# One gated feed-forward kernel on one core: the first product copied into the second PSUM bank and added onto by TensorE

## The chip, the core and the metric

The kernel runs on one core of one Trainium2 chip. The engines are TensorE (PE), VectorE (DVE), ScalarE (ACT), GpSimd (POOL) and SyncE (SP, which issues the loads). The metric is device microseconds of one execution, the median of several runs.

## What is computed

The input is 1024 tokens of 512 features, all fp32. A Mamba-2 block with RMS norms comes first, then two gated feed-forward layers, each followed by an addition and a layer norm:

```python
mlp = silu(h2 @ gate_w.T) * (h2 @ up_w.T) @ down_w.T      # 1792 inner features
...
up = xt @ W_up.T                                          # 1376 inner features
gate = jax.nn.silu(xt @ W_gate.T)
y = gate * up @ W_down.T
```

The change touches only how `gate` and `up` of these two layers are formed.

## The kernel before

**Two stretches.** The Mamba block and the first four feature tiles of the MLP (first token half) fill the first 185 us. Then a loop runs over "units" 2 to 25 (`PLAIN = 2`, `UNITS = 26`). A unit is one pair of 128-feature tiles of gate and up, for one half of the tokens (512). There are four stages: units 2 to 6 (MLP, first half), 7 to 13 (MLP, second half), 14 to 19 (second layer, first half) and 20 to 25. `s` is the stage and `k` the unit's place in it. Units 19 and 25 are narrow: one feature tile instead of two (`WIDTH`).

**Seven products instead of eight.** Gate and up of a unit are a 2 by 2 block product (gate and up against the two halves of 512 features, for two groups of 256 tokens). It is done by Winograd's form of Strassen's scheme, with seven products of half the size and sums around them. POOL forms the four sums of weight blocks (`weight_sums`, S1 to S4, into `pair_raw`), DVE the four sums of token blocks (`token_sums`, once per stage, into `xt`). Each factor is split into a rounded part and the rest (`_hi` by ACT, `_lo` by DVE), and every product is three matmuls, so that a full unit's product is 12 matmuls of 256 columns. The results gather in three PSUM banks, named here with what is in them:

- `B_1`: product 1, then product 2 added on. This is the gate of the first token group, and ACT takes its silu (`silu_first`).
- `B_2`: product 6, then 7, then 4 added on.
- `B_3`: product 5, then product 3 added on.

Product 1 belongs in the sums of `B_2` too. ACT copies it to SBUF (`p1s`), and DVE adds it in every time that a partial sum of `B_2` is read. So DVE has five sums with a bank operand in a unit: `sum_u2` (after product 6), `sum_u3` (after product 7), `sum_c22` (`B_3` + u3), `sum_c21` (after product 4) and `sum_c12` (`B_3` after product 3, + u2). `gate` multiplies both gates and ups in one instruction of 1024 elements, `g_round` (ACT) and `g_rest` (DVE) split the result, and `down` multiplies it with the down weights into four banks: 24 matmuls of 512 columns.

**The order is written by hand.** Each engine runs its own list in order, and semaphores tie the lists together. PE's order in unit u is: products 1, 6, 5, 2, 7, then `down(u - 1)`, then products 4 and 3. Its waits: product 6 waits for `sum_c21` of the unit before (it overwrites `B_2`), product 5 for `sum_c12` of the unit before, product 7 for `sum_u2` and the rest of S3, S4 (`sums_rest(u, 1)`), `down(u - 1)` for `g_rest(u - 1)`, product 4 for `sum_u3`, product 3 for `sum_c22`. `down_round(u)` on ACT and `down_rest(u)` on DVE split the next down weights. They wait for the end of `down(u - 1)`, since there is one buffer.

**Work that comes only in some units**, all of it on DVE between `sums_rest(u + 1, 0)` and `down_rest(u)`: the four `join` at k = 0 (bank + residual), the four `moments` at k = 1 (mean and variance), `ln_lo` at k = 2 and 3, `token_sums` at k = 3 and 4 with `rest_t` at k = 4. Units 3 and 4 do the token sums of the second stage. In units with k = 2 and 3 of stages 1 and 2, PE transposes the normed rows (`ln_t`), and ACT scales (`ln_apply`) and rounds them (`ln_hi`).

**Loads.** SP loads the four weight blocks of unit u + 2 into the one buffer `raw` when both parts of unit u + 1 are split (`raw_rest(u + 1, 0)` and `(u + 1, 1)`) and POOL has made its sums of it.

## Time and profile before

| what | us |
| --- | --- |
| median of 3 runs (lowest to highest) | 589.62 (588.08 to 591.49) |
| the profiled execution | 587.64 |
| its span, first to last instruction | 585.9 |
| of that the units, to the end of the last `down` | 185.2 to 577.2 |
| mean granted TensorE clock | 0.982 |

The profile is of one execution, with its own time of 587.64 us: 1.7 us more than its span, and 2.0 us under the median. Line numbers are those of the kernel before. A duration is that of one instruction from its start to its end. PE's matmuls overlap, so their pitch is read from the starts. "<-issue" names no releaser. It stands where an instruction ahead in the sequencer did the waiting.

### The profile page before, as it was taken

How to read it: one execution, taken by the hardware profiler on the slowest of the kernel's cores; microseconds unless marked ns; L12 is line 12 of the kernel's file. 1: busy time of each engine (PE TensorE's matmuls, PEld its weight loads, DVE VectorE, ACT ScalarE, POOL GpSimd, SP SyncE). 2: the span in 40 equal slices, each digit the busy share in tenths (PEclk: the TensorE clock that was granted, in tenths of full speed). 3: DMA queues.
4: the chain of work that ended last, by engine and by line, in shares of the span. 5: the costliest groups of instructions: out<-in, count | busy, mean ns of one | idle time of the engine just before them, and what ended most of it. 6: DMA issues, size and time to landing. Idle time of an engine off the chain costs nothing. (4 is left out here: it accounts for less than half of the span.)

```text
span 585.9 us, 8848 instructions
## 1 busy us (share of the span) xinstructions
PE 539.7 (92%) x3280; PEld 470.6 (80%) x3280; DVE 469.9 (80%) x581; ACT 313.9 (54%) x474; POOL 302.9 (52%) x295
## 2 busy tenths in 40 slices
PE   5998998998999998999999999998999888999983
PEld 4886676775788997899889888997898778889972
DVE  4695797678677789988888989768879988888765
ACT  4686766654645544454466545444665454454532
POOL 5589575456250455545484255544843554594413
PEclk8899999899999999999999999999999989999998
DMA  7323201300302311232222202233222022222501
GB/s 257 122 73 109 89 37 36 109 1 0 126 19 84 115 64 65 107 109 109 109 109 108 95 19 104 107 109 109 110 109 79 30 91 107 109 109 109 198 0 72
DMA packets 13722, 53.01 MB, mean 90 GB/s; under 512 B 2160, under 2 KB 2160, under 8 KB 10608
## 3 DMA queue, kind: packets, MB, share of 16 engines
q1 hardware_dynamic: 13680, 52.46, 24.9%
q8 instruction: 26, 0.43, 0.3%
q14 instruction: 16, 0.13, 0.1%
HBM read 50.35 MB, written 2.10 MB: 90 GB/s over the span
## 5 line engine op out<-in xcount | busy, mean ns | idle before, releaser
L469 POOL TENSOR_TENSOR pair_raw<-raw 128x512 f32<-128x512 f32 x24 | 41.3, 1722 | 185.8 <-DMA raw<-in_units 185.8
L536 PE MATMUL bank<-t_hi,pair_hi 128*128 128x256 f32 x276 | 80.1, 290 | 17.5 <-issue 9.9
L1417 DVE TENSOR_TENSOR pair_lo<-pair_raw,pair_hi 128x1024 fp32r<-128x1024 f32 x48 | 80.9, 1685 | 3.0 <-ACT pair_hi L1073 2.3
L1073 ACT ACTIVATE pair_hi<-pair_raw 128x1024 fp32r<-128x1024 f32 x48 | 50.9, 1062 | 57.8 <-POOL pair_raw L471 39.1
L536 PE MATMUL bank<-act_hi,pair_hi 128*128 128x512 f32 (+1 forms) x216 | 78.2, 362 | 0.7 <-ACT dt_row L907 0.5
L536 PE MATMUL bank<-down_hi,g_hl 128*128 128x512 f32 x196 | 77.5, 396 | 0.6 <-DVE g_hl L1464 0.5
L537 PE MATMUL bank<-down_lo,g_hl 128*128 128x512 f32 x196 | 77.3, 394 | 0.0
L538 PE MATMUL bank<-down_hi,g_hl 128*128 128x512 f32 x196 | 77.2, 394 | 0.0
L538 PE MATMUL bank<-t_hi,pair_lo 128*128 128x256 f32 x276 | 77.2, 280 | 0.0
L537 PE MATMUL bank<-t_lo,pair_hi 128*128 128x256 f32 x276 | 77.0, 279 | 0.0
L537 PE MATMUL bank<-act_lo,pair_hi 128*128 128x512 f32 (+1 forms) x216 | 75.1, 348 | 0.0
L538 PE MATMUL bank<-act_hi,pair_lo 128*128 128x512 f32 (+1 forms) x216 | 75.0, 347 | 0.0
L536 PEld LDWEIGHTS bank<-t_hi,pair_hi 128*128 128x128 f32 x276 | 51.8, 188 | 22.1 <-issue 11.5
L1409 DVE TENSOR_TENSOR raw_lo<-raw,raw_hi 128x1024 fp32r<-128x1024 f32 (+1 forms) x48 | 54.4, 1134 | 0.7 <-ACT raw_hi L1061 0.7
L475 POOL TENSOR_TENSOR pair_raw<-raw,pair_raw 128x512 f32<-128x512 f32 x24 | 54.5, 2272 | 0.0
L537 PEld LDWEIGHTS bank<-t_lo,pair_hi 128*128 128x128 f32 x276 | 52.1, 189 | 0.0
L538 PEld LDWEIGHTS bank<-t_hi,pair_lo 128*128 128x128 f32 x276 | 51.9, 188 | 0.0
L536 PE MATMUL bank<-act_hi,raw_hi 128*128 128x256 f32 x184 | 51.6, 280 | 0.0
L537 PE MATMUL bank<-act_lo,raw_hi 128*128 128x256 f32 x184 | 51.3, 279 | 0.0
L538 PE MATMUL bank<-act_hi,raw_lo 128*128 128x256 f32 x184 | 51.3, 279 | 0.0
L1018 ACT ACTIVATE down_hi<-down_raw 128x1024 fp32r<-128x1024 f32 (+1 forms) x23 | 24.0, 1043 | 50.4 <-PE bank L538 50.4
L473 POOL TENSOR_TENSOR pair_raw<-raw 128x512 f32<-128x512 f32 x24 | 48.8, 2034 | 1.2 <-DVE pair_lo L1234 1.2
(177 smaller groups left out, 1429.4 us busy)
## 6 DMA issues: line engine op xcount, KB each, us to landing
raw<-in_units SPq DMA_DIRECT2D x24, 1024.0 KB, 4.8
down_raw<-in_downs SPq DMA_DIRECT2D x22, 512.0 KB, 5.7
pair_raw<-in_pairs SPq DMA_DIRECT2D x16, 512.0 KB, 3.3
resid<-in_x SPq DMA_DIRECT2D x8, 256.0 KB, 6.0
down_raw<-in_firsts_w SPq DMA_DIRECT2D x8, 256.0 KB, 3.6
out<-resid SPq DMA_DIRECT2D x8, 256.0 KB, 4.6
ln_b<-in_ln SPq DMA_DIRECT2D x2, 256.0 KB, 5.1
down_raw<-in_downs SPq DMA_DIRECT2D x1, 256.0 KB, 5.1
```

Of the source, the lines that this page charges most:

```text
L469: pool.tensor_tensor(total(S1), block(raw, A21), block(raw, A22), ALU.add).then_inc(sums, 1)
L473: pool.tensor_tensor(total(S3), block(raw, A11), block(raw, A21), ALU.subtract).then_inc(sums, 1)
L475: pool.tensor_tensor(total(S4), block(raw, A12), total(S2), ALU.subtract).then_inc(sums, 1)
L536: pe.matmul(dst, w_hi, m_hi, start=start, stop=False, skip_group_check=shared)
L537: pe.matmul(dst, w_hi, m_lo, start=False, stop=False, skip_group_check=shared)
L538: return pe.matmul(dst, w_lo, m_hi, start=False, stop=stop, skip_group_check=shared)
L1018: act.activation(down_of(u)[1], down_of(u)[0], ACT.Copy).then_inc(dhi, 1)
L1073: act.activation(pair_hi[:, part, :, :, :].rearrange("p j k f -> p (j k f)"), pair_raw[:, part, :, :, :].rearrange("p j k f -> p (j k f)") ...
L1409: dve.tensor_tensor(raw_lo[:, blocks, :, :, :].rearrange("p s f k q -> p (s f k q)"), raw[:, blocks, :, :, :].rearrange("p s f k q -> p (s ...
L1417: dve.tensor_tensor(pair_lo[:, part, :, :, :].rearrange("p j k f -> p (j k f)"), pair_raw[:, part, :, :, :].rearrange("p j k f -> p (j k f)"),
```

## The change

ACT copies product 1 from `B_1` into `B_2` (`p1_copy`), and product 6 is added onto it (`first` is now False), as 7 and 4 are. `B_2` then holds u2, u3 and c21 as such. `p1s` and `u3s` are gone. ACT copies u2 out of `B_2` (`u2_copy`) and product 5 out of `B_3` into `cu` (`p5_copy`). DVE keeps two sums: `sum_c22` (`B_2` + the copied product 5) and `sum_c12`. `sum_u2`, `sum_u3` and `sum_c21` are gone. `gate` is in two parts of 512 elements: `gate_first` multiplies straight out of `B_2`, `gate_second` in SBUF.

PE's order becomes 1, 5, 6, 2, 7, `down(u - 1)`, 3, 4. Product 5 waits for `sum_c12` of the unit before, product 6 for `p1_copy`, which waits for `gate_first` of the unit before, and product 7 for `u2_copy` and `sums_rest(u, 1)`. `p5_copy` waits for `g_rest` of the unit before, since it writes `cu`. Block A22 of the raw weights gets a second buffer (`a22_hi`, `a22_lo`, in the place of `p1s` and `u3s`), so that `round_raw(u + 1, 1)` and `raw_rest(u + 1, 1)` move ahead of `down_round(u)` and `down_rest(u)`. `rest_t` of k = 5 moves behind `sum_c22`, and three of the four `ln_apply` stand together.

```diff
         t1_hi = sb("t1_hi", [P, KT, HT], F32R)
         t1_lo = sb("t1_lo", [P, KT, HT], F32R)
 
-        p1s = sb("p1s", [P, 2 * QT])
+        a22_hi = sb("a22_hi", [P, 2, 2, P], F32R)
         u2s = sb("u2s", [P, 2 * QT])
-        u3s = sb("u3s", [P, 2 * QT])
+        a22_lo = sb("a22_lo", [P, 2, 2, P], F32R)
         sg = sb("sg", [P, 2, 2 * QT])
...
+        def raw_split(u, part):
+
+            if part == 0:
+                return raw_hi[:, A11:A22, :, :, :], raw_lo[:, A11:A22, :, :, :]
+            if u % 2:
+                return [t.rearrange("p (s f) k q -> p s f k q", s=1) for t in (a22_hi[:, :, :, :], a22_lo[:, :, :, :])]
+            return raw_hi[:, A22:A21, :, :, :], raw_lo[:, A22:A21, :, :, :]
 
...
 
@@ -758,39 +769,36 @@
                 if u == PLAIN:
                     pe.wait_ge(silu_rdy, STEPS)
                 wait(pe, silu1_rdy, u - PLAIN)
-                product(u, B_1, raw_hl, A11, act_hi[:, half, :, :], act_lo[:, half, :, :], 0, 0, True).then_inc(p1_ps, 1)
-
-            def product6(u, half):
+                product(u, B_1, raw_hl(u), A11, act_hi[:, half, :, :], act_lo[:, half, :, :], 0, 0, True).then_inc(p1_ps, 1)
+
+            def product5(u, half):
                 pe.wait_ge(sum_lo_s[0], u - PLAIN + 1)
-                if u == PLAIN:
-                    pe.wait_ge(gated_rdy, STEPS)
-                wait(pe, c21_rdy, u - PLAIN)
-                pe.wait_ge(t_lo_s, 2 * (STAGE_OF[u] + 1))
-                product(u, B_2, sum_hl, S2, t_hi[half], t_lo[half], 2, 1, True).then_inc(p6_ps, 1)
...
-            def product5(u, half):
                 wait(pe, c12_rdy, u - PLAIN)
                 if u == PLAIN:
                     pe.wait_ge(h2t_lo, NCH)
+                pe.wait_ge(t_lo_s, 2 * (STAGE_OF[u] + 1))
                 product(u, B_3, sum_hl, S1, t_hi[half], t_lo[half], 0, 0, True).then_inc(p5_ps, 1)
+
+            def product6(u, half):
+
+                pe.wait_ge(p1_rdy, u - PLAIN + 1)
+                product(u, B_2, sum_hl, S2, t_hi[half], t_lo[half], 2, 1, False).then_inc(p6_ps, 1)
+
+            def product2(u, half):
+                product(u, B_1, raw_hl(u), A12, act_hi[:, half, :, :], act_lo[:, half, :, :], 2, 0, False).then_inc(p2_ps, 1)
 
             def product7(u, half):
                 pe.wait_ge(sum_lo_s[1], u - PLAIN + 1)
                 pe.wait_ge(u2_rdy, u - PLAIN + 1)
                 product(u, B_2, sum_hl, S3, t_hi[half], t_lo[half], 0, 1, False).then_inc(p7_ps, 1)
...
-            def product2(u, half):
-                pe.wait_ge(p1_rdy, u - PLAIN + 1)
-                product(u, B_1, raw_hl, A12, act_hi[:, half, :, :], act_lo[:, half, :, :], 2, 0, False).then_inc(p2_ps, 1)
-
-            def product4(u, half):
-                pe.wait_ge(u3_rdy, u - PLAIN + 1)
-                pe.wait_ge(raw_lo_s[1], u - PLAIN + 1)
-                product(u, B_2, raw_hl, A22, t_hi[half], t_lo[half], 2, 0, False).then_inc(p4_ps, 1)
-
             def product3(u, half):
                 pe.wait_ge(c22_rdy, u - PLAIN + 1)
                 product(u, B_3, sum_hl, S4, act_hi[:, half, :, :], act_lo[:, half, :, :], 2, 1, False).then_inc(p3_ps, 1)
+
+            def product4(u, half):
+                pe.wait_ge(raw_lo_s[1], u - PLAIN + 1)
+                product(u, B_2, raw_hl(u), A22, t_hi[half], t_lo[half], 2, 0, False).then_inc(p4_ps, 1)
...
                 product1(u, half)
+                product5(u, half)
                 product6(u, half)
-                product5(u, half)
                 product2(u, half)
...
             down(UNITS - 2, CPH // 2, CPH)
             down(UNITS - 1, 0, CPH)
 
@@ -997,7 +1005,7 @@
                 elif n == 1:
                     act.wait_ge(o_ps, NCH)
                 else:
...
@@ -1021,15 +1029,33 @@
 
                 cols = slice(0, WIDTH[u] * QT)
                 act.wait_ge(p1_ps, u - PLAIN + 1)
-                wait(act, c21_rdy, u - PLAIN)
-                act.activation(p1s[:, cols], B_1[:, cols], ACT.Copy).then_inc(p1_rdy, 1)
+                if u == PLAIN:
+                    act.wait_ge(gated_rdy, STEPS)
+                wait(act, g1_rdy, u - PLAIN)
+                act.activation(B_2[:, cols], B_1[:, cols], ACT.Copy).then_inc(p1_rdy, 1)
+
+            def u2_copy(u):
+
+                cols = slice(0, WIDTH[u] * QT)
+                act.wait_ge(p6_ps, u - PLAIN + 1)
+                wait(act, c12_rdy, u - PLAIN)
+                act.activation(u2s[:, cols], B_2[:, cols], ACT.Copy).then_inc(u2_rdy, 1)
+
+            def p5_copy(u):
+
+                cols = slice(0, WIDTH[u] * QT)
+                act.wait_ge(p5_ps, u - PLAIN + 1)
+                if u == PLAIN:
+                    act.wait_ge(gated_lo, STEPS)
+                wait(act, g_lo_s, u - PLAIN)
+                act.activation(cu[:, 1, cols], B_3[:, cols], ACT.Copy).then_inc(p5_rdy, 1)
...
@@ -1039,7 +1065,8 @@
 
             def g_round(u):
 
-                act.wait_ge(g_rdy, u - PLAIN + 1)
+                act.wait_ge(g1_rdy, u - PLAIN + 1)
+                act.wait_ge(g2_rdy, u - PLAIN + 1)
...
@@ -1197,25 +1225,25 @@
                     g_round(u - 1)
                 if s and k == 2:
                     ln_apply(s - 1, 0)
-                    ln_apply(s - 1, 1)
+                u2_copy(u)
...
                 silu_first(u)
                 if ln and k in (2, 3):
                     ln_hi(s - 1, 2 * k - 4)
+                if ln and k in (4, 5):
+                    round_t(s + 1, k - 4)
                 if more:
                     round_raw(u + 1, 0)
                     round_sums(u + 1, 0)
+                    round_raw(u + 1, 1)
                 if s and k == 2:
-                    ln_apply(s - 1, 2)
-                    ln_apply(s - 1, 3)
+                    for i in range(1, CPH):
+                        ln_apply(s - 1, i)
                 down_round(u)
                 if ln and k in (2, 3):
                     ln_hi(s - 1, 2 * k - 3)
-                if more:
-                    round_raw(u + 1, 1)
             silu_second(UNITS - 1)
             g_round(UNITS - 1)
...
-            def sum_u2(u):
-
-                dve.wait_ge(p1_rdy, u - PLAIN + 1)
-                dve.wait_ge(p6_ps, u - PLAIN + 1)
-                wait(dve, c12_rdy, u - PLAIN)
-                dve.tensor_tensor(u2s[:, cols(u)], B_2[:, cols(u)], p1s[:, cols(u)], ALU.add).then_inc(u2_rdy, 1)
-
-            def sum_u3(u):
+            def sum_c22(u):
+
+                dve.wait_ge(p5_rdy, u - PLAIN + 1)
                 dve.wait_ge(p7_ps, u - PLAIN + 1)
-                wait(dve, c22_rdy, u - PLAIN)
-                dve.tensor_tensor(u3s[:, cols(u)], B_2[:, cols(u)], p1s[:, cols(u)], ALU.add).then_inc(u3_rdy, 1)
-
-            def sum_c22(u):
-                dve.wait_ge(p5_ps, u - PLAIN + 1)
-                dve.wait_ge(u3_rdy, u - PLAIN + 1)
-                if u == PLAIN:
-                    dve.wait_ge(gated_lo, STEPS)
-                wait(dve, g_lo_s, u - PLAIN)
-                dve.tensor_tensor(cu[:, 1, cols(u)], B_3[:, cols(u)], u3s[:, cols(u)], ALU.add).then_inc(c22_rdy, 1)
-
-            def sum_c21(u):
-                dve.wait_ge(p4_ps, u - PLAIN + 1)
-                dve.tensor_tensor(cu[:, 0, cols(u)], B_2[:, cols(u)], p1s[:, cols(u)], ALU.add).then_inc(c21_rdy, 1)
+                dve.tensor_tensor(cu[:, 1, cols(u)], B_2[:, cols(u)], cu[:, 1, cols(u)], ALU.add).then_inc(c22_rdy, 1)
 
             def sum_c12(u):
                 dve.wait_ge(p3_ps, u - PLAIN + 1)
                 dve.wait_ge(u2_rdy, u - PLAIN + 1)
-                wait(dve, g_rdy, u - PLAIN)
+                wait(dve, g2_rdy, u - PLAIN)
                 dve.tensor_tensor(sg[:, 1, cols(u)], B_3[:, cols(u)], u2s[:, cols(u)], ALU.add).then_inc(c12_rdy, 1)
 
-            def gate(u):
+            def gate_first(u):
                 dve.wait_ge(silu1_rdy, u - PLAIN + 1)
+                dve.wait_ge(p4_ps, u - PLAIN + 1)
+                wait(dve, g_lo_s, u - PLAIN)
+                dve.tensor_tensor(cu[:, 0, cols(u)], B_2[:, cols(u)], sg[:, 0, cols(u)], ALU.mult).then_inc(g1_rdy, 1)
+
+            def gate_second(u):
                 dve.wait_ge(silu2_rdy, u - PLAIN + 1)
-                dve.wait_ge(c21_rdy, u - PLAIN + 1)
-                dve.tensor_tensor(cu[:, :, cols(u)], cu[:, :, cols(u)], sg[:, :, cols(u)], ALU.mult).then_inc(g_rdy, 1)
+                dve.wait_ge(c22_rdy, u - PLAIN + 1)
+                dve.tensor_tensor(cu[:, 1, cols(u)], cu[:, 1, cols(u)], sg[:, 1, cols(u)], ALU.mult).then_inc(g2_rdy, 1)
...
+            sums_rest(PLAIN, 1)
...
                 if u > PLAIN:
-                    sum_c12(u - 1)
-                    gate(u - 1)
-                sum_u2(u)
-                sums_rest(u, 1)
-                if u > PLAIN:
+                    gate_first(u - 1)
+                    gate_second(u - 1)
+                    sums_rest(u, 1)
                     g_rest(u - 1)
                 if u == PLAIN + 3:
                     rest_t(1, 1)
-                if ln and k == 5:
-                    rest_t(s + 1, 1)
-                sum_u3(u)
                 sum_c22(u)
                 if more:
                     raw_rest(u + 1, 0)
                     sums_rest(u + 1, 0)
+                    raw_rest(u + 1, 1)
...
+                if ln and k == 5:
+                    rest_t(s + 1, 1)
                 down_rest(u)
-                sum_c21(u)
-                if more:
-                    raw_rest(u + 1, 1)
+                sum_c12(u)
```

**DVE, one wide unit without extra work**, from `sum_c12` of unit 23 to just ahead of `sum_c12` of unit 24. Before (`L1453` is `sum_c12`, `L1459` `gate`, `L1430` `sum_u2`, `L1464` `g_rest`, `L1435` `sum_u3`, `L1443` `sum_c22`, `L1447` `sum_c21`, `L1409` `raw_rest`, `L1417` `sums_rest`, `L1388` `down_rest`):

```order
L1453 TENSOR_TENSOR sg<-bank,u2s 128x512
L1459 TENSOR_TENSOR cu<-cu,sg 128x1024
L1430 TENSOR_TENSOR u2s<-bank,p1s 128x512
L1417 TENSOR_TENSOR pair_lo<-pair_raw,pair_hi 128x1024
L1464 TENSOR_TENSOR g_hl<-cu,g_hl 128x2x2x256
L1435 TENSOR_TENSOR u3s<-bank,p1s 128x512
L1443 TENSOR_TENSOR cu<-bank,u3s 128x512
L1409 TENSOR_TENSOR raw_lo<-raw,raw_hi 128x1024
L1417 TENSOR_TENSOR pair_lo<-pair_raw,pair_hi 128x1024
L1388 TENSOR_TENSOR down_lo<-down_raw,down_hi 128x1024
L1447 TENSOR_TENSOR cu<-bank,p1s 128x512
L1409 TENSOR_TENSOR raw_lo<-raw,raw_hi 128x512
```

Now, from `sum_c12` on (`L1464`; `L1470` and `L1475` are the two gates, `L1446` `sums_rest`, `L1480` `g_rest`, `L1458` `sum_c22`, `L1438` `raw_rest`, `L1416` `down_rest`):

```order
L1464 TENSOR_TENSOR sg<-bank,u2s 128x512
L1470 TENSOR_TENSOR cu<-bank,sg 128x512
L1475 TENSOR_TENSOR cu<-cu,sg 128x512
L1446 TENSOR_TENSOR pair_lo<-pair_raw,pair_hi 128x1024
L1480 TENSOR_TENSOR g_hl<-cu,g_hl 128x2x2x256
L1458 TENSOR_TENSOR cu<-bank,cu 128x512
L1438 TENSOR_TENSOR raw_lo<-raw,raw_hi 128x1024
L1446 TENSOR_TENSOR pair_lo<-pair_raw,pair_hi 128x1024
L1438 TENSOR_TENSOR a_lo<-raw,a_hi 128x512
L1416 TENSOR_TENSOR down_lo<-down_raw,down_hi 128x1024
```

Three sums are gone and one gate has become two. The short `raw_rest` (here into the second buffer, `a_lo`) has moved ahead of `down_rest`. The row behind each piece is the next `sum_c12`: before it came two rows behind `down_rest`, and now it comes right behind it.

**ACT, the same unit.** Before (`L1073` is `round_sums`, `L1038` `silu_second`, `L1025` `p1_copy`, `L1048` `g_round`, `L1033` `silu_first`, `L1061` `round_raw`, `L1018` `down_round`):

```order
L1073 ACTIVATE pair_hi<-pair_raw 128x1024
L1038 ACTIVATE sg<-sg 128x512
L1025 ACTIVATE p1s<-bank 128x512
L1048 ACTIVATE g_hl<-cu 128x2x2x256
L1033 ACTIVATE sg<-bank 128x512
L1061 ACTIVATE raw_hi<-raw 128x1024
L1073 ACTIVATE pair_hi<-pair_raw 128x1024
L1018 ACTIVATE down_hi<-down_raw 128x1024
L1061 ACTIVATE raw_hi<-raw 128x512
```

Now (`L1101` `round_sums`, `L1064` `silu_second`, `L1035` `p1_copy`, `L1075` `g_round`, `L1042` `u2_copy`, `L1051` `p5_copy`, `L1059` `silu_first`, `L1089` `round_raw`, `L1026` `down_round`):

```order
L1101 ACTIVATE pair_hi<-pair_raw 128x1024
L1064 ACTIVATE sg<-sg 128x512
L1035 ACTIVATE bank<-bank 128x512
L1075 ACTIVATE g_hl<-cu 128x2x2x256
L1042 ACTIVATE u2s<-bank 128x512
L1051 ACTIVATE cu<-bank 128x512
L1059 ACTIVATE sg<-bank 128x512
L1089 ACTIVATE raw_hi<-raw 128x1024
L1101 ACTIVATE pair_hi<-pair_raw 128x1024
L1089 ACTIVATE a_hi<-raw 128x512
L1026 ACTIVATE down_hi<-down_raw 128x1024
```

`p1_copy` writes a bank and keeps its place, two copies stand between `g_round` and `silu_first`, and the short `round_raw` is ahead of `down_round`.

## Rows read from the trace of the kernel before

**Rows 1.** The page, busy time, share of span and instructions of each engine.

```profile
PE 539.7 (92%) x3280; PEld 470.6 (80%) x3280; DVE 469.9 (80%) x581; ACT 313.9 (54%) x474; POOL 302.9 (52%) x295
```

**Rows 2.** Windows: start:end, us, busy (instructions) per engine, clock, DMA, GB/s.

```profile
185.20:577.20 392.00, 370.14 (x2529) 338.83 (x2527) 331.33 (x365) 197.29 (x247) 194.53 (x140) 1.00 0.26 96
...
544.90:560.20 15.30, 15.30 (x110) 14.34 (x110) 12.11 (x13) 7.55 (x9) 7.21 (x4) 1.00 0.57 190
```

**Rows 3.** Timeline, PE, unit 23: start, us, engine, line, operation [idle <-releaser].

```profile
536.64 0.40 PE L536 MATMUL bank<-down_hi,g_hl 128*128 128x512 f32 x1
...
542.10 0.28 PE L536 MATMUL bank<-t_hi,raw_hi 128*128 128x256 f32 x1
```

**Rows 4.** Groups of PE, units: busy us, mean ns, idle before <-releasers.

```profile
L536 PE MATMUL bank<-t_hi,pair_hi 128*128 128x256 f32 x276 | 80.1, 290 | 17.5 <-issue 9.9 <-DVE pair_lo L1417 7.1 <-DVE sg L1453 0.2
...
L543 PE MATMUL bank<-ident,resid 128*128 128x128 f32 x32 | 5.0, 280 | 3.3 <-DVE act_lo L1561 1.9 <-ACT resid L1081 1.3
```

**Rows 5.** Groups of DVE, forms apart, the same stretch.

```profile
L1417 DVE TENSOR_TENSOR pair_lo<-pair_raw,pair_hi 128x1024 fp32r<-128x1024 f32 x48 | 80.9, 1685 | 3.0 <-ACT pair_hi L1073 2.3
...
L1459 DVE TENSOR_TENSOR cu<-cu,sg 128x1024 f32<-128x1024 f32 x22 | 27.0, 1226 | 17.3 <-issue 17.3
...
L1435 DVE TENSOR_TENSOR u3s<-bank,p1s 128x512 f32<-128x512 f32 x22 | 15.2, 691 | 17.6 <-PE bank L538 17.4
...
L1447 DVE TENSOR_TENSOR cu<-bank,p1s 128x512 f32<-128x512 f32 x22 | 15.0, 681 | 0.0
L1453 DVE TENSOR_TENSOR sg<-bank,u2s 128x512 f32<-128x512 f32 x22 | 15.0, 680 | 0.0
...
L1548 DVE BATCH_NORM_STATS2 bn<-resid 128x6 f32<-128x512 f32 x14 | 9.4, 668 | 0.0
```

**Rows 6.** Groups of ACT, forms apart, the same stretch.

```profile
L1048 ACT ACTIVATE g_hl<-cu 128x1024 fp32r<-128x1024 f32 x22 | 23.4, 1063 | 20.1 <-DVE cu L1459 20.1
L1018 ACT ACTIVATE down_hi<-down_raw 128x1024 fp32r<-128x1024 f32 x22 | 23.4, 1062 | 47.3 <-PE bank L538 47.3
...
L1038 ACT ACTIVATE sg<-sg 128x512 f32<-128x512 f32 x22 | 13.9, 632 | 27.0 <-DVE sg L1453 26.8
...
L1025 ACT ACTIVATE p1s<-bank 128x512 f32<-128x512 f32 x22 | 12.8, 582 | 0.9 <-PE bank L538 0.9
```

**Rows 7.** Timeline, DVE and PE, end of unit 4 and start of unit 5.

```profile
228.26 1.52 DVE L1356 TENSOR_TENSOR xt<-xt 128x256 f32<-128x256 f32 x1
...
232.10 1.22 DVE L1388 TENSOR_TENSOR down_lo<-down_raw,down_hi 128x1024 fp32r<-128x1024 f32 x1
...
234.43 0.68 DVE L1453 TENSOR_TENSOR sg<-bank,u2s 128x512 f32<-128x512 f32 x1
...
234.02 0.36 PE L536 MATMUL bank<-t_hi,pair_hi 128*128 128x256 f32 x1 [1.27 <-issue]
```

**Rows 8.** Timeline, DVE and PE, product 7 of unit 4.

```profile
220.09 1.21 DVE L1417 TENSOR_TENSOR pair_lo<-pair_raw,pair_hi 128x1024 fp32r<-128x1024 f32 x1
...
221.36 0.39 PE L536 MATMUL bank<-t_hi,pair_hi 128*128 128x256 f32 x1 [0.77 <-DVE pair_lo L1417]
```

**Rows 9.** Timeline, SP, POOL and DVE, the weights of unit 5.

```profile
216.70 0.33 SPq L285 DMA_DIRECT2D raw<-in_units  x1
...
221.62 2.01 POOL L469 TENSOR_TENSOR pair_raw<-raw 128x512 f32<-128x512 f32 x1 [8.85 <-DMA raw<-in_units]
...
227.22 2.29 POOL L475 TENSOR_TENSOR pair_raw<-raw,pair_raw 128x512 f32<-128x512 f32 x1
...
226.13 2.21 DVE L1417 TENSOR_TENSOR pair_lo<-pair_raw,pair_hi 128x1024 fp32r<-128x1024 f32 x1
```

**Rows 10.** Timeline, PE, narrow unit 19, and the window of the half clock.

```profile
467.25 0.36 PE L536 MATMUL bank<-t_hi,pair_hi 128*128 128x256 f32 x1 [1.84 <-issue]
...
471.85 0.39 PE L536 MATMUL bank<-t_hi,pair_hi 128*128 128x256 f32 x1 [1.55 <-DVE pair_lo L1417]
...
473.10:476.50 3.40, 3.40 (x9) 2.63 (x10) 3.31 (x4) 0.74 (x2) 3.32 (x3) 0.52 0.01 2
```

46 lines of the change are left out of this document (25 added, 21 removed).

## The prediction

> **What bounds the kernel now.** I read the page first: PE is busy for 92% of the span and DVE for 80% [rows 1]. So PE sets the time and only its idle time can be won. The windows come next. The units take 392.0 us, and one unit without any stall takes 15.30 us for 7 products and one `down` [rows 2]. In the same unit `down` takes 542.10 - 536.64 = 5.46 us [rows 3], so a product has (15.30 - 5.46) / 7 = 1.41 us. That gives the stretch without stalls: 22 full units at 15.30, two narrow ones at half of that, the half-size `down` of the step ahead of the units 2.7, and eight groups of transposes, 3.5 (5.0 us busy [rows 4], overlapping their neighbours). The sum is 336.6 + 15.3 + 2.7 + 3.5 = 358.1 us. **33.9 us** of the 392.0 are stalls, what restarts cost, and slow clock. That is all that this change can win, since it touches nothing ahead of the units and nothing behind the last `down`.
>
> The groups of PE then show where: most idle time is in front of t_hi,pair_hi, the first matmul of product 6 or 7, released by "issue" or by the DVE's `pair_lo`, and 3.3 us are in front of the transposes [rows 4]. The timeline tells the two kinds apart. Product 6 of unit 5 waits 1.27 us until 234.02. DVE ran without a pause until `sum_c12` began at 234.43: token sums, `rest_t`, `down_rest` at 232.10, then `sum_c21`, which product 6 waits for [rows 7]. The other kind is product 7 of unit 4: 0.77 us, until `sums_rest` (220.09 + 1.21) is done, which stands behind `sum_u2`, and that waits for product 6 [rows 8]. So PE waits where DVE, in its fixed order, is behind. DVE is the second engine on the path, in the units with extra work above all.
>
> **What the change does to the engines' load.** DVE loses three sums, 0.691, about the same, and 0.681 us [rows 5]: 2.06 us a unit. The gate of 1.226 becomes two parts of some 0.69 (as `sum_c21`, bank and SBUF, or `sum_u3`): +0.15. Net -1.9 us of DVE a full unit, some 43 us over all units, nearly all beside PE's work. ACT gains two copies at 0.582 us as `p1_copy` has it [rows 6], +1.16 a unit. It is 54% busy [rows 1], so load is no matter, but places are. `p1_copy` now writes a bank. No row shows that. The nearest is the same copy into SBUF, 0.582, and the dearest ACT form of 512 elements here is 0.632 [rows 6]. I take 0.58, with 0.5 and 0.8 as ends. PE's matmul count stays.
>
> **The new chain in a unit without extra work.** Let 0 be the issue of the first matmul behind `down`. PE's plan is: product 3 to 1.41, product 4 to 2.83, product 1 of the next unit to 4.24, product 5 to 5.65, 6 to 7.06, 2 to 8.47, 7 to 9.88, `down` to 15.34. A result is there 0.15 later. Against it:
> - `down_round` starts at 0.15 and takes 1.06 [rows 6], `down_rest` 1.22 [rows 7], `sum_c12` 0.68 [rows 5]: done at 3.2. Product 5 needs it at 4.24.
> - `gate_first`: 3.9. `p1_copy` starts when product 1 is there, 4.4, and is done at 5.0. Product 6 needs it at 5.65. Slack 0.65, which also covers the upper end for the copy into the bank. So the new wait costs nothing as long as product 5 is its cover. Without that cover it would cost 0.75 a unit.
> - `silu_second` 0.63 from 3.3, `gate_second` to 4.7 (5.2 beside POOL), `sums_rest` to 5.9 (7.4). `g_round` 5.0 to 6.1, `u2_copy` 7.2 to 7.8. Product 7 needs both at 8.47. This stall goes: nothing on DVE waits for product 6 any more.
> - `g_rest`: 7.3 free, 9.6 if each step meets POOL. `down` needs it at 9.88.
> - `p5_copy` waits for `g_rest`, and ACT's queue behind it (`silu_first`, both `round_raw`, `round_sums`) waits too. So `round_raw` ends at about 11.9, `round_sums` 12.9, and DVE gets its two long rests and the short one done at about 15.0, with `down_rest` due at 16.5. No stall.
>
> **The weights.** Before, the load of unit 5's blocks was issued at 216.70, behind the short `raw_rest`. POOL began at 221.62 and ended at 229.51, and `sums_rest` took 2.21 us beside it, against 1.21 alone [rows 8, 9]. The end of `down` ahead of that load lies at about 212 (product 7 at 221.36 [rows 8], less its wait of 0.77 and six products of 1.41), so the issue came 4.6 behind it. With the short rest done at 15.0, the issue comes at about 0. POOL then starts near 5 (4.9 from issue to start, as here) and ends near 12, so `sums_rest(u + 1, 0)` costs 1.2 and not 2.2. The other side: `sums_rest(u, 1)` and `g_rest` now meet POOL, up to +1 us each, within the slack above. The row says that a DVE and a POOL instruction both last as long as the two together. The Trainium skill (SBUF — State Buffer, section "SBUF: two separate sides") calls this an exclusive lock, in which the loser waits for the other's whole instruction. By that rule a DVE step could wait for a full POOL instruction, 2.29 us, and the sum would be that of rival 2 below.
>
> **What is left in the units with extra work.** DVE's plan behind 15.0, with 1.22 + 0.68 for `down_rest` and `sum_c12` at the end, must be done at 15.34 + 4.24 = 19.6. So extra work up to 2.7 us is free.
> - Token sums and `rest_t` (units 4, 11, 18): 232.10 - 228.26 = 3.84 us [rows 7], of it about 1.1 beside POOL, so 2.8. ACT's `round_t` delays the rests by 1.0 more. Late by 1.2, three times: 3.6.
> - Moments (8, 15, 21): four times 0.668 [rows 5] with 0.18 each for the aggregate, 3.4 in all: late by 0.7 to 1.6, three times: 3.3.
> - k = 2 and 3 (9, 16; 10, 17): `ln_hi` stands ahead of the rests on ACT, and at k = 2 three `ln_apply` stand ahead of `down_round`. About 1.3 and 0.7 each: 4.0.
> - Joins (7, 14, 20) are bound to the end of `down`, and `down_rest` comes at its old place: 0.
> - The narrow units 19 and 25: products last 0.70, so the covers halve. Before, unit 19 lost 1.84 and 1.55 us in two waits, and then the clock fell to its lower level, 0.52 granted over 3.4 us [rows 10]. Now product 7 must wait for `sums_rest` and `u2_copy` behind the wide gate, and `down` for `g_rest`: some 2.2 each, 4.4.
> - When product 5 starts late, `g_rest` ends up to 0.75 late for `down`. 1.5 in all.
>
> The sum left is 16.8 us, so 33.9 - 16.8 = **17 us** go. The profiled execution had 587.64 us, so 570.6. It was 2.0 under the median of the runs, so I predict **572.5** for the median, 2.9% less.
>
> **Rivals.**
> 1. *Nearly every stall goes.* If the rests are ready by 14 instead of 15 (POOL never in DVE's way, `g_rest` at 7.3), the units with extra work lose under 0.5 us each, and 6 to 8 us are left. That gives 587.64 - 26 + 2 = 563.6. For it: a DVE with 43 us less to do. Against it: `p5_copy` ties ACT's queue to `g_rest`.
> 2. *The contention moves onto the chain.* `gate_second`, `sums_rest` and `g_rest` each wait for POOL, 2.29 us an instruction at worst [rows 9]. If they lose 3.2 us together, `g_rest` ends at 7.3 + 3.2 = 10.5 and `down` starts 0.6 late in each of 22 units, 13 us. That leaves a gain of 4: 585.5. It decides from the point where the three steps lose more than 2.5 us together. This is what the SBUF page's rule would give if the loser were always DVE. [Rows 9] has `sums_rest` losing 1.0 beside two POOL instructions, which speaks for less.
> 3. *The new wait in front of product 6 sets the pace: slower.* In the old kernel `sum_c12` of unit 4 ended at 234.43 + 0.68 = 235.1 [rows 7], 6.7 us behind the end of `down` (product 7 at 221.36 [rows 8], 1.5 and 5.46 later). If the rests don't come earlier, because the loads don't, product 5 waits for it in the units with extra work by 0.9 us more than product 6 did (8 us), and `gate_first` plus a copy of over 0.8 keep product 6 back by 0.7 in each full unit (15 us), against 7 us of product 7 stalls won. That is 587.6 + 16 + 2, about 605 at the worst and 597 in the middle. It decides once `p1_copy` ends later than 1.4 us behind product 1.
> 4. *No change*: the stalls at product 6 reappear at product 5 in the same size, and what product 7 wins goes to `down`. 588 to 591.
>
> **How the numbers follow.** The forecast has 0.5 (566 to 579), rival 1 0.2, rival 2 0.15, rival 4 0.07, rival 3 0.08. A measurement of this kernel can tell about 0.5% from no change, which is 3 us. A hundredth of rival 2's chance falls inside that, and all of rival 4's. So faster 0.84, same 0.08, slower 0.08. The range of 8 in 10 leaves out rivals 3 and 4 and a little of 1 and 2: 561 to 585.
>
> **What the profile would show.** Right: the units end some 17 us earlier. No DVE idle time waits for product 6, and PE's idle time in front of products 6 and 7 is under 5 us in the full units. The largest PE wait is for `sum_c12` in front of product 5, in the units with token sums, moments or `ln_apply`. `p1_copy` into the bank is at 0.5 to 0.65 us. POOL's sums start about 5 us behind the end of `down`, and `sums_rest(u + 1, 0)` is at 1.2 to 1.3 us. ACT idles in front of `p5_copy` until `g_rest`. Wrong: PE idle in front of `down` in most units (rival 2), in front of product 6 in most units (rival 3), or a copy into the bank of over 0.8 us.

## The result, and the profile after

| | before | after |
| --- | --- | --- |
| median (lowest to highest), us | 589.37 (588.08 to 591.49), 4 runs | 566.9 (565.57 to 568.3), 4 runs |
| profiled execution / its span, us | 587.64 / 585.9 | 568.3 / 566.6 |
| the units, first product to the end of the last `down`, us | 392.0 | 372.4 |
| of that over the 358.1 of a stretch without stalls | 33.9 | 14.3 |

The ratio of the medians is 0.9616, with a 95% interval of 0.9578 to 0.9653. The forecast was 572.5 in a range of 561 to 585. The kernel became faster as forecast, by 22.5 us instead of 17.

The page of the changed kernel, busy time per engine, answers to [rows 1]:

```profile
PE 535.7 (95%) x3280; PEld 470.3 (83%) x3280; DVE 435.1 (77%) x533; ACT 335.2 (59%) x522; POOL 286.6 (51%) x295
```

Its windows, columns as in [rows 2]: all units, and then one unit whose DVE also does the four `join`:

```profile
185.40:557.90 372.50, 364.94 (x2530) 337.62 (x2528) 295.27 (x317) 218.57 (x295) 178.40 (x140) 1.00 0.29 101
372.30:387.70 15.40, 15.40 (x111) 14.43 (x110) 12.85 (x15) 8.50 (x11) 7.04 (x4) 1.00 0.33 116
```

DVE has 36 us less to do in the units (331.3 to 295.3), ACT 21 more. PE is idle for 7.6 us of them, where it was idle for 21.9. The groups of PE show which idle time is left, answering to [rows 4]:

```profile
L544 PE MATMUL bank<-t_hi,pair_hi 128*128 128x256 f32 x276 | 78.7, 285 | 4.5 <-issue 2.1 <-DVE pair_lo L1446 2.0 <-ACT u2s L1042 0.2
```

In front of the products on `pair_hi` 17.5 us have become 4.5, over half of it at two places: the narrow unit 19, and unit 21. Read from the starts, the first matmul behind product 1 (product 6 before, 5 now) waited 9.8 us in the full units and waits 2.5. Product 7 waited 5.6 there and waits 0.6, the transposes waited 4.3 and wait 2.9, and `down` waited 0.2 and waits 0.3. The waits of the two narrow units fell from 6.8 to 3.7 us.

The groups of DVE, answering to [rows 5]:

```profile
L1446 DVE TENSOR_TENSOR pair_lo<-pair_raw,pair_hi 128x1024 fp32r<-128x1024 f32 x48 | 76.9, 1605 | 0.1
...
L1480 DVE TENSOR_TENSOR g_hl<-cu,g_hl 128x1024 fp32r<-128x1024 f32 x22 | 34.1, 1548 | 2.0 <-ACT g_hl L1075 1.8
...
L1475 DVE TENSOR_TENSOR cu<-cu,sg 128x512 f32<-128x512 f32 x22 | 22.4, 1018 | 1.8
L1458 DVE TENSOR_TENSOR cu<-bank,cu 128x512 f32<-128x512 f32 x22 | 15.2, 691 | 43.0 <-PE bank L546 41.6 <-ACT cu L1051 1.5
```

`sum_c22` (`L1458`) is where DVE now waits for PE: 41.6 us of idle time in front of it. That is DVE's reserve, one stretch per unit, and at this point DVE is no longer behind. `gate_second` (`L1475`) takes 1018 ns on average. It takes 690 where it doesn't meet POOL, and up to 1.84 us where it does.

The groups of ACT, answering to [rows 6]:

```profile
L1042 ACT ACTIVATE u2s<-bank 128x512 f32<-128x512 f32 x22 | 13.1, 595 | 18.7 <-PE bank L546 18.6
...
L1035 ACT ACTIVATE bank<-bank 128x512 f32<-128x512 f32 x22 | 12.8, 582 | 10.8 <-PE bank L546 10.6
```

The copy into the bank takes 582 ns, as the copy of the same product into SBUF did before. It waits for PE's product 1 and for nothing on DVE.

**One unit against the plan.** The timeline of DVE behind unit 14. Product 3, the plan's zero, starts at 384.81:

```profile
386.27 1.21 DVE L1416 TENSOR_TENSOR down_lo<-down_raw,down_hi 128x1024 fp32r<-128x1024 f32 x1
387.40 0.67 DVE L1464 TENSOR_TENSOR sg<-bank,u2s 128x512 f32<-128x512 f32 x1
388.01 0.67 DVE L1470 TENSOR_TENSOR cu<-bank,sg 128x512 f32<-128x512 f32 x1
388.78 0.69 DVE L1475 TENSOR_TENSOR cu<-cu,sg 128x512 f32<-128x512 f32 x1
389.39 2.35 DVE L1446 TENSOR_TENSOR pair_lo<-pair_raw,pair_hi 128x1024 fp32r<-128x1024 f32 x1
391.65 2.32 DVE L1480 TENSOR_TENSOR g_hl<-cu,g_hl 128x1024 fp32r<-128x1024 f32 x1
```

The same stretch of POOL:

```profile
388.88 1.77 POOL L477 TENSOR_TENSOR pair_raw<-raw 128x512 f32<-128x512 f32 x1 [7.75 <-DMA raw<-in_units]
390.73 2.16 POOL L479 TENSOR_TENSOR pair_raw<-pair_raw,raw 128x512 f32<-128x512 f32 x1
392.85 2.30 POOL L481 TENSOR_TENSOR pair_raw<-raw 128x512 f32<-128x512 f32 x1
395.11 1.31 POOL L483 TENSOR_TENSOR pair_raw<-raw,pair_raw 128x512 f32<-128x512 f32 x1
```

And two copies of ACT in it:

```profile
389.27 0.58 ACT L1035 ACTIVATE bank<-bank 128x512 f32<-128x512 f32 x1 [0.53 <-PE bank L546]
...
394.07 0.60 ACT L1051 ACTIVATE cu<-bank 128x512 f32<-128x512 f32 x1 [1.35 <-DVE g_hl L1480]
```

`sum_c12` is done 3.3 us behind the zero (plan 3.2), `gate_first` at 3.9 (3.9), `p1_copy` at 5.0 (5.0), `gate_second` at 4.7 (4.7), `sums_rest` at 6.9 (5.9 to 7.4), `g_rest` at 9.2 (7.3 to 9.6). POOL starts at 4.1 (5) and ends at 11.6 (12). This is the chain as forecast. `gate_second` is just ahead of POOL, and the two steps that meet it come in the upper half of their ranges.

### The profile page after: what moved, and what is told of

It reads as the page before. It is cut to its first block, busy times and chain, and to the rows that moved or that the text cites. A ratio compares the mean times of both kernels' runs of the same rounds, so it can differ in the third digit from the quotient of the medians.

```text
span 566.6 us, 8848 instructions
## 1 busy us (share of the span) xinstructions
PE 535.7 (95%) x3280; PEld 470.3 (83%) x3280; DVE 435.1 (77%) x533; ACT 335.2 (59%) x522; POOL 286.6 (51%) x295
## 4 chain that ended last, share of the span: by engine, by line
PE 74%; DVE 10%; POOL 9%; issue 3%; ACT 2%; DMA 1%; SPq 0%; POOLq 0%; DVEq 0%; ACTq 0%
PE bank L544 23%; PE bank L546 22%; PE bank L545 22%; DVE pair_lo L1446 3%; POOL dv L420 1%; DVE cu L1475 1%; PE bank L551 1%; POOL dv L414 1%; PE bank L636 1%; PE bank L650 1%; DVE xbc L1295 1%; PE bank L646 1%; POOL dv L421 1%; DMA resid<-in_x 1%; DVE raw_lo L1438 1%
## 5 line engine op out<-in xcount | busy, mean ns | idle before, releaser
L477 POOL TENSOR_TENSOR pair_raw<-raw 128x512 f32<-128x512 f32 x24 | 40.4, 1685 | 160.9 <-DMA raw<-in_units 160.9
L544 PE MATMUL bank<-t_hi,pair_hi 128*128 128x256 f32 x276 | 78.7, 285 | 4.5 <-issue 2.1
L544 PE MATMUL bank<-act_hi,pair_hi 128*128 128x512 f32 (+1 forms) x216 | 79.4, 368 | 0.2 <-DVE act_lo L1284 0.2
L1446 DVE TENSOR_TENSOR pair_lo<-pair_raw,pair_hi 128x1024 fp32r<-128x1024 f32 x48 | 76.9, 1605 | 0.1
L1026 ACT ACTIVATE down_hi<-down_raw 128x1024 fp32r<-128x1024 f32 (+1 forms) x23 | 24.0, 1042 | 58.8 <-PE bank L546 58.8
L1101 ACT ACTIVATE pair_hi<-pair_raw 128x1024 fp32r<-128x1024 f32 x48 | 50.8, 1059 | 10.4 <-PE bank L546 7.8
L1438 DVE TENSOR_TENSOR raw_lo<-raw,raw_hi 128x1024 fp32r<-128x1024 f32 (+1 forms) x36 | 45.9, 1274 | 9.8 <-ACT raw_hi L1089 9.8
L1458 DVE TENSOR_TENSOR cu<-bank,cu 128x512 f32<-128x512 f32 (+1 forms) x24 | 16.1, 669 | 44.1 <-PE bank L546 41.6
L544 PEld LDWEIGHTS bank<-act_hi,pair_hi 128*128 128x128 f32 x216 | 42.7, 198 | 8.0 <-issue 2.9
```

The lines of the kernel that those rows point to most:

```text
L477: pool.tensor_tensor(total(S1), block(raw, A21), block(raw, A22), ALU.add).then_inc(sums, 1)
L544: pe.matmul(dst, w_hi, m_hi, start=start, stop=False, skip_group_check=shared)
L1026: act.activation(down_of(u)[1], down_of(u)[0], ACT.Copy).then_inc(dhi, 1)
L1101: act.activation(pair_hi[:, part, :, :, :].rearrange("p j k f -> p (j k f)"), pair_raw[:, part, :, :, :].rearrange("p j k f -> p (j k f)") ...
L1438: dve.tensor_tensor(lo.rearrange("p s f k q -> p (s f k q)"), raw[:, blocks, :, :, :].rearrange("p s f k q -> p (s f k q)"), f32(hi.rearra ...
L1446: dve.tensor_tensor(pair_lo[:, part, :, :, :].rearrange("p j k f -> p (j k f)"), pair_raw[:, part, :, :, :].rearrange("p j k f -> p (j k f)"),
```

## The experiments

Each ratio is to the kernel before, run on the same chip: medians of 588.07 us (19 runs) for e1 to e4, 588.10 (13) for e5 to e8, 587.48 (9) for e9 to e12. "Excess" is the time of the units over 358.1 us.

### What each part is worth

**e3: product 6 ahead of product 5.** The changed kernel with the old order, so that the new wait has no cover. The waits for the weight sums and the token sums move to product 6 with it.

```diff
...
                 product1(u, half)
+                product6(u, half)
                 product5(u, half)
-                product6(u, half)
```

> The changed kernel with PE's old order 1, 6, 5: product 6 directly behind product 1. The copy into the bank loses its cover. Forecast: 0.15 for the result, 0.58 for the copy and 0.1 around it, about 0.8 us in each of 22 full units and 0.6 in the narrow ones, 19 us in all, less what it overlaps with stalls of product 5 (2): 582 to 586. Rival (DVE alone decides, the place of the copy doesn't matter): under 3 us over the changed kernel, 570 at most.

Measured: 584.53 us (10 runs), 0.994 [0.9917, 0.9964]. PE's group:

```profile
L544 PE MATMUL bank<-t_hi,pair_hi 128*128 128x256 f32 x276 | 79.7, 289 | 21.2 <-ACT bank L1035 20.2 <-DVE pair_lo L1446 1.0
```

The wait stands where the forecast put it, 20.2 us on `p1_copy`. The swap of the two products is worth about 18 us. Without it the change would gain hardly anything.

**e2: the short part late.** The changed kernel, with the short `round_raw` and `raw_rest` at their old places.

```diff
                     round_sums(u + 1, 0)
-                    round_raw(u + 1, 1)
...
+                if more:
+                    round_raw(u + 1, 1)
...
                     sums_rest(u + 1, 0)
-                    raw_rest(u + 1, 1)
...
                 down_rest(u)
+                if more:
+                    raw_rest(u + 1, 1)
                 sum_c12(u)
```

> The changed kernel with the short round_raw and raw_rest back at their old places (behind down_round and down_rest). The second buffer and all else stay. Theory A: 3 to 7 us over the changed kernel, 570 to 574: loads issued 4 us later, the sums_rest behind sum_c22 back at 2.2 us, product 5 late in the units with extra work. Rival W: most of the gain is lost, 578 or more.

Measured: 573.26 us (4 runs), 0.9743 [0.9702, 0.9785], as forecast. PE's group has 11.8 us:

```profile
L544 PE MATMUL bank<-t_hi,pair_hi 128*128 128x256 f32 x276 | 80.0, 290 | 11.8 <-issue 9.3 <-DVE sg L1465 1.8 <-ACT u2s L1042 0.3
```

The short rest now stands between `down_rest` and `sum_c12`, and product 5 waits for that. The early rest is worth 6 to 7 us.

**e1: the early short part alone.** The kernel before, with the second A22 buffer and the early short `round_raw` and `raw_rest`, and nothing else of the change. `u3s` lies in a tile that is no longer used.

```diff
                     round_sums(u + 1, 0)
+                    round_raw(u + 1, 1)
...
                     sums_rest(u + 1, 0)
+                    raw_rest(u + 1, 1)
...
                 sum_c21(u)
-                if more:
-                    raw_rest(u + 1, 1)
```

> The kernel before with one part of the change alone: the second buffer for block A22 and the short round_raw and raw_rest ahead of down_round and down_rest (the buffers lie where p1s and u3s lay, u3s lies in the dead tile y). The five sums and PE's order stay. Theory A (DVE's sums and the wait for product 6 in DVE's list carry most of the gain, the earlier weights a quarter at most): 2 to 6 us less than before, 583 to 587, with product 7 still waiting about 0.4 to 0.6 us in most units. Rival W (the earlier load and POOL's earlier sums carry most): 12 us less or more, 577 or under.

Measured: 585.08 us (10 runs), 0.9948 [0.9924, 0.9972]. PE's groups:

```profile
L546 PE MATMUL bank<-t_hi,pair_hi 128*128 128x256 f32 x276 | 79.8, 289 | 12.5 <-DVE pair_lo L1431 9.8 <-issue 2.6
...
L546 PE MATMUL bank<-down_hi,g_hl 128*128 128x512 f32 x186 | 73.8, 397 | 3.9 <-DVE g_hl L1478 3.9
```

In the full units product 6's wait falls from 9.8 to 3.5 us, but `down`'s rises from 0.2 to 4.4, and product 7's from 5.6 to 7.4. DVE is no less loaded: what comes earlier in one place is missing in the next. The same edit is worth 3 us on the old kernel and 6 to 7 on top of the rest.

**e5: the three sums put back as a load.** The changed kernel with three added instructions per unit on DVE that compute nothing that is used (512 elements, SBUF to SBUF): behind `gate_second`, ahead of `sum_c22` and ahead of `sum_c12`.

```diff
...
+                dve.tensor_tensor(hid[:, cols(u)], hid[:, cols(u)], hid[:, cols(u)], ALU.subtract).then_inc(again, 1)
...
                     gate_second(u - 1)
+                    extra(u)
                     sums_rest(u, 1)
...
+                extra(u)
                 sum_c22(u)
...
                 down_rest(u)
+                extra(u)
                 sum_c12(u)
```

> The changed kernel with three DVE instructions of 512 elements more in each unit, on a dead tile (hid minus hid, two SBUF inputs, about 0.69 us alone), so that DVE has the old number: one behind gate_second, one ahead of sum_c22, one ahead of sum_c12. Nobody waits for their results. Theory A: it is DVE's place in its list that counts. The one ahead of sum_c22 falls into idle time, the other two use up most of the slack of the light units (0.2 us each at the worst), and the eight units with extra work start product 5 some 1.3 us later: 8 to 18 us over the changed kernel, 574 to 584. Rival (DVE's sum of work is the bound): all of 24 times 2.1 us, 45 us more, over 605. Rival (PE alone bounds by now): under 3 us more.

Measured: 585.57 us (10 runs), 0.9959 [0.9939, 0.9979], some 19 us over the changed kernel and 1.6 over the upper end of the forecast. DVE's groups:

```profile
L1472 DVE TENSOR_TENSOR hid<-hid 128x512 f32<-128x512 f32 x65 | 76.8, 1182 | 0.0
...
L1458 DVE TENSOR_TENSOR cu<-bank,cu 128x512 f32<-128x512 f32 x22 | 15.0, 681 | 10.3 <-PE bank L546 10.3
```

The added instructions take 1182 ns each, and not the 690 of a sum with a bank operand: 77 us where the removed sums had 45. That is why the miss is upward, and the run overstates what the three sums alone cost. DVE's reserve in front of `sum_c22` falls from 41.6 to 10.3 us, and PE waits again where it did before (in the full units 12.6 us in front of product 5, 5.1 in front of 7, 4.4 in front of the transposes). So a DVE with this load takes the gain away, also with the new order and the copies in place. How much of it the three sums take by themselves is not shown, as the load put back is 1.7 times theirs. Nor were the smaller moves of the change (`rest_t`, the `ln_apply`, the gate in two parts) tried alone.

### How much cover the copy has

**e6 and e7: the copy two and three times.** The changed kernel, with `p1_copy` repeated, each waiting for the one ahead. e6 has one more copy, e7 two.

```diff
+                act.activation(B_2[:, cols], B_1[:, cols], ACT.Copy).then_inc(again, 1)
+                act.wait_ge(again, 1 * (u - PLAIN) + 1)
                 act.activation(B_2[:, cols], B_1[:, cols], ACT.Copy).then_inc(p1_rdy, 1)
```

> The changed kernel with the copy of product 1 into the second bank done twice, one after the other (the same data), so that product 6 gets it 0.65 us later. By the prediction's plan the copy has 0.65 us of slack under product 5: 0 to 4 us over the changed kernel, up to 570. Rival (the cover is thinner than that, product 6 already starts on the copy's heels): 0.6 us in each of 24 units, 14 us, 580.

> The changed kernel with the copy of product 1 done three times, product 6 gets it 1.3 us later. Past the slack of 0.65 us each further 0.1 us is paid in each full unit: 0.65 times 24, 13 to 18 us over the changed kernel, 579 to 584. If e6 costs nothing and this costs 13 or more, the slack lies between. Rival (ACT's load counts and not the place): twice what e6 costs.

Measured: e6 567.48 us (4 runs), 0.9672 [0.9621, 0.9723]; e7 580.4 (4 runs), 0.9867 [0.9824, 0.991]. PE's group in e6:

```profile
L544 PE MATMUL bank<-t_hi,pair_hi 128*128 128x256 f32 x276 | 81.1, 294 | 5.2 <-issue 2.7 <-DVE pair_lo L1448 1.4 <-ACT bank L1037 1.0
```

and in e7:

```profile
L544 PE MATMUL bank<-t_hi,pair_hi 128*128 128x256 f32 x276 | 80.7, 292 | 15.8 <-ACT bank L1039 13.1 <-issue 1.5 <-DVE pair_lo L1450 0.9
```

One more copy of 0.58 us costs nothing that can be told from the noise, and the second one costs 13 us, or 0.6 in each of 22 units. Both came as forecast. The cover therefore ends a little over 0.6 us behind where the copy ends now, which is the slack of 0.65 that the plan had.

### What is left

**e9: the changed kernel again**, beside the next three.

> The changed kernel itself, on the same chip as e10 to e12, as their measure. Its first measurement gave a ratio of 0.9616 to the kernel before, 0.958 to 0.965: about 565 to 567 here. If the profiled execution of the first measurement (568.3, the slowest of its four) was high by chance, the profiled one here has its units end earlier by 1 to 2 us with the same stalls.

Measured: 566.07 us (5 runs), 0.9642 [0.9618, 0.9665]. The excess is 13.8 us, where the first profile had 14.3: 0.5 us earlier and not 1 to 2.

**e8: the second transposes behind product 3.**

```diff
...
+                product3(u, half)
                 if ln and k in (2, 3):
                     ln_t(s - 1, 2 * k - 3)
-                product3(u, half)
                 product4(u, half)
```

> The changed kernel with the second transpose of units with k = 2 and 3 (stages 1 and 2) behind product 3 instead of ahead of it. In the changed kernel it waits 1.49 and 1.40 us (units 9 and 16) for ln_lo of the first one, with product 3 ready to run. Forecast: that wait is filled by product 3, 2.5 to 3 us less than the changed kernel, 562 to 563. Rival (ln_hi behind it then comes late on ACT, with round_sums, silu_second and p1_copy behind it): the wait moves to product 6, no difference.

Measured: 564.79 us (4 runs), 0.9607 [0.9573, 0.9641]. The transposes' wait falls from 2.9 us to 0.11 and the excess to 10.8, which is what the forecast wanted. The median is 1.8 us over the forecast. By the ratios it wins 0.5 to 2.1 us on the two measurements of the changed kernel, and its interval overlaps both of theirs, so in the time of the kernel the gain is not shown.

**e4: product 5 in a tile of its own**, so that `p5_copy` doesn't wait for `g_rest`.

```diff
...
-                wait(act, g_lo_s, u - PLAIN)
-                act.activation(cu[:, 1, cols], B_3[:, cols], ACT.Copy).then_inc(p5_rdy, 1)
...
+                wait(act, c22_rdy, u - PLAIN)
+                act.activation(hid[:, cols], B_3[:, cols], ACT.Copy).then_inc(p5_rdy, 1)
...
-                dve.tensor_tensor(cu[:, 1, cols(u)], B_2[:, cols(u)], cu[:, 1, cols(u)], ALU.add).then_inc(c22_rdy, 1)
...
+                wait(dve, g_lo_s, u - PLAIN)
+                dve.tensor_tensor(cu[:, 1, cols(u)], B_2[:, cols(u)], hid[:, cols(u)], ALU.add).then_inc(c22_rdy, 1)
```

> The changed kernel with product 5 copied into a tile of its own (the dead tile hid) instead of cu, so that p5_copy doesn't wait for g_rest of the unit before, and sum_c22 waits for it instead. Theory A says that ACT's list is tied to g_rest and delays the rests by about 1 us: the units with token sums gain 0.3 us each, the narrow units up to 0.5, in all 1 to 2 us less than the changed kernel, 565 to 566. Rival (no one waits for that part of ACT's list, since DVE waits for product 7): no difference, within 0.5 us.

Measured: 564.33 us (4 runs), 0.9596 [0.9561, 0.9631]; excess 11.4. Product 7 of the full units waits 0.1 us instead of 0.6, and the two waits at the head of unit 19 (0.6 and 0.2) are gone, while product 5 of unit 21 waits 1.5 instead of 1.05. Most of the rest of what the excess lost is a stretch of slow clock at unit 19, 1.6 us, which this run doesn't have (last section). So the tie of ACT's queue to `g_rest`, which spoke against rival 1, costs about 1 us in waits by the traces. In the medians that isn't shown, as the interval overlaps those of the changed kernel.

**e10: the joins later**, behind `gate_first` of the unit.

```diff
...
                     gate_first(u - 1)
+                    if s and k == 1:
+                        for t in range(CPH):
+                            join(s - 1, t)
                     gate_second(u - 1)
...
-                if s and k == 0:
-                    for t in range(CPH):
-                        join(s - 1, t)
```

> The changed kernel with the four joins of a stage behind down_rest, sum_c12 and gate_first instead of ahead of them. In unit 20, whose down is that of a narrow unit and half as long, product 5 of unit 21 waits 1.05 us for sum_c12 behind the joins, which the prediction had at 0. Forecast: that wait goes and some 0.3 in front of down comes instead, 0.5 to 1 us less than the changed kernel. Rival (gate_second and g_rest now late): up to 1 us more.

Measured: 567.08 us (4 runs), 0.9657 [0.9634, 0.968]: no gain. Its median is 1.0 us over that of e9, which is within the noise. Product 5 of unit 21 waits no more, but PE's groups show what took its place:

```profile
L544 PE MATMUL bank<-t_hi,pair_hi 128*128 128x256 f32 x276 | 78.7, 285 | 4.9 <-DVE pair_lo L1446 2.3 <-issue 1.2 <-ACT u2s L1042 1.1
...
L544 PE MATMUL bank<-down_hi,g_hl 128*128 128x512 f32 x184 | 72.1, 392 | 0.9 <-issue 0.6 <-DVE g_hl L1480 0.2
```

In the full units product 7 waits 2.3 us in all instead of 0.6, and `down` 0.9 instead of 0.3. Joins ahead of `gate_second` push `g_round`, `u2_copy` and `sums_rest` back. The excess is 13.9, as in e9, though e10 doesn't have the slow stretch of unit 19: one wait of 1.0 us was traded for some 2.6.

**e11: e8 and e10 together. e12: e4 on top of both.**

> The changed kernel with the late transposes of e8 and the late joins of e10. The waits are in different units, so the two add up: 2.9 us and 0.5 to 1, together 3 to 4 us less than e9. Rival: e8's median was only 0.5 us under the first measurement of the changed kernel, so 1 to 1.5 us less.

> e11 with the tile of its own for product 5 (e4) too: p5_copy no longer waits for g_rest. e4 removed the waits at the head of unit 19 and the fall of the clock there: 1 to 3 us less than e11, 4 to 7 less than e9, the shortest of all, about 560. Rival (e4's gain came from the same waits as e8's and e10's): no less than e11.

Measured: e11 564.43 us (5 runs), 0.9614 [0.959, 0.9638], excess 11.0; e12 563.63 (4 runs), 0.9601 [0.9576, 0.9626], excess 9.5. Both forecasts failed. e11 is 1.6 us under e9 and not 3 to 4, which is what its rival had, and e12 is 0.8 under e11 and 2.4 under e9, 3.6 us over the 560 expected of it. e12 has the shortest median of all, though its interval still touches that of e9. Neither e11 nor e12 has the slow stretch, so 1.6 us of what their profiles win is the clock's and not shown to be the edits'. Of e12's excess 2.2 us are product 7 in full units and 2.8 the waits of the narrow ones. No run here tried to exchange `sums_rest` and `gate_second` in unit 19.

## Why the prediction was right, and where it wasn't

**The budget and the direction held.** 33.9 us of stalls were there to win and 16.8 were to be left. Left are 14.3. That the two are so near is partly luck: by the table below the terms that were too large make 8.5 us together, and those that were too small or missing make 6.0. All gain lies between the first product of unit 2 and the last `down`, as forecast. Rival 4 fell: the stalls at product 6 didn't come back at product 5. Rival 3's mechanism exists (e3, e7) but its condition isn't met, since `p1_copy` ends 0.6 us ahead of its bound. By the time alone rival 1 (563.6) is 3.3 us off and the forecast 5.6 us: 566.9 is at the very edge of the forecast's own band of 566 to 579. The mechanism speaks for the forecast. Rival 1 wanted POOL never in DVE's way, `g_rest` at 7.3, and 6 to 8 us left over. POOL was in the way (`g_rest` at 9.2), and 14.3 us are left. What rival 1 had nearly right is the rests: it had them ready by 14, the forecast at 15.0, and in unit 15 they were ready at 14.4.

**Of the signs, one failed.** The largest waits of PE were to be those of product 5 for `sum_c12` in the units with token sums, moments or `ln_apply`. They are 1.95 us in front of product 7 of the narrow unit 19, 1.49 and 1.40 in front of the second transposes, and 1.05 in front of product 5 of unit 21, behind the joins. Behind moments product 5 waits 0.36 us once (unit 22), and behind token sums 0.6 once (unit 19). `sums_rest(u + 1, 0)` is at 1.2 us in most units as forecast, but 2.2 to 2.3 in seven. DVE lost 36 us of load and not 43, since `gate_second` was put at 0.69 us and takes 1.02 on average. The 5.46 us of `down` were read in unit 23 and not in the unit of the window (24), which changes nothing, as neither has a stall.

**Rival 2 fell because never more than two of its three steps meet POOL.** It priced a POOL instruction at 2.29 us. The two timelines above say otherwise. `sums_rest` is recorded from 389.39, but POOL's instruction runs to 390.65, and `sums_rest` ends 1.09 behind that, at 391.74. POOL's next is recorded from 390.73 and ends at 392.89, 1.15 behind 391.74. `g_rest` is recorded from 391.65 and ends 1.08 behind 392.89. So the engines take turns, each for some 1.1 us, and a recorded 2.3 holds half a wait. The rule of the Trainium skill (SBUF — State Buffer, section "SBUF: two separate sides") says that the one that starts first has the shared port pair for its whole instruction while the other is blocked, and the trace agrees. A DVE instruction can lose about 1.2 us to each POOL instruction that it meets. This price alone doesn't rule the rival out: three steps that all meet POOL would lose some 3.4 us, and it decides from 2.5. But the three steps lost at most 2.3 us together in any unit, against 0.69 and twice 1.21 alone. Behind unit 14 `gate_second` came in time, and the other two met POOL. Where `gate_second` comes later, it is the first two that meet POOL. DVE in unit 5:

```profile
231.98 1.83 DVE L1475 TENSOR_TENSOR cu<-cu,sg 128x512 f32<-128x512 f32 x1
233.73 2.34 DVE L1446 TENSOR_TENSOR pair_lo<-pair_raw,pair_hi 128x1024 fp32r<-128x1024 f32 x1
235.99 1.21 DVE L1480 TENSOR_TENSOR g_hl<-cu,g_hl 128x1024 fp32r<-128x1024 f32 x1
```

and POOL beside it:

```profile
233.34 1.65 POOL L479 TENSOR_TENSOR pair_raw<-pair_raw,raw 128x512 f32<-128x512 f32 x1
236.21 2.17 POOL L481 TENSOR_TENSOR pair_raw<-raw 128x512 f32<-128x512 f32 x1 [1.23 <-DVE pair_lo L1446]
```

POOL's third sum writes over what `sums_rest` reads, and so waits for its end (236.07). By then `g_rest` has started, and it is POOL that loses. That tie in the kernel, which the prediction didn't use, is what keeps the third meeting away. `sum_c22`, which reads a bank, ran beside POOL's sums in 20 of 22 full units and never took more than 0.69 us.

**The leftover, term by term** (us):

| term | forecast | measured |
| --- | --- | --- |
| token sums, units 4, 11, 18 | 3.6 | 0.6 |
| moments, units 8, 15, 21 | 3.3 | 0.4 |
| k = 2 and 3 | 4.0 | 2.9 |
| joins | 0 | 1.3 |
| narrow units 19 and 25 | 4.4 | 5.3 (waits 3.7, slow clock 1.6) |
| `down` late | 1.5 | 0 |
| start, units 2 and 3 | not in the sum | 1.0 |
| restarts, pitch (what remains) | not in the sum | 2.8 |

- **Token sums and moments were over-sized.** The plan had the rests done at 15.0 and 1.9 for `down_rest` and `sum_c12`. In unit 15 the short rest ends 399.24 - 384.81 = 14.4 behind the zero, and the four moments take 3.3. `sum_c12` is done at 404.15, 19.3 behind the zero where 19.6 was the bound. In unit 4 it was 19.4, and the forecast had 20.8. Two sizes were off. ACT's queue was 0.6 earlier than planned. And adding up durations counts the overlap of neighbours: each instruction is recorded some 0.08 us before the one ahead of it ends, which makes half a microsecond over six or more. What the token units still cost comes later: `gate_second` and `sums_rest` start later and both meet POOL (1.83 and 2.34 us), so that product 7 of unit 5 waits 0.38. Behind the token sums of unit 18 the bound is tighter, since product 1 of the narrow unit 19 is half as long: its product 5 waits 0.6 us, which the table counts with the narrow units.
- **k = 2 and 3 had nearly the right size for a wrong reason.** ACT's `ln_apply` never made `down_round` late for product 5. At k = 3 nothing waits. At k = 2 the second transposes wait 1.49 and 1.40 us, in units 9 and 16. The cause starts on POOL, whose small steps for `rstd` and `shift` stand ahead of its sums. Its timeline in unit 9:

```profile
295.92 1.18 POOL L493 TENSOR_SCALAR shift<-mv 128x1 f32<-128x1 f32 x1
297.06 0.56 POOL L496 TENSOR_TENSOR rstd<-rstd,half_neg 128x1 f32<-128x1 f32 x1
297.77 0.19 POOL L500 TENSOR_TENSOR shift<-shift,rstd 128x1 f32<-128x1 f32 x1
297.91 1.32 POOL L477 TENSOR_TENSOR pair_raw<-raw 128x512 f32<-128x512 f32 x1
...
300.57 2.30 POOL L481 TENSOR_TENSOR pair_raw<-raw 128x512 f32<-128x512 f32 x1
302.83 2.29 POOL L483 TENSOR_TENSOR pair_raw<-raw,pair_raw 128x512 f32<-128x512 f32 x1
```

DVE's, behind it:

```profile
301.74 2.21 DVE L1446 TENSOR_TENSOR pair_lo<-pair_raw,pair_hi 128x1024 fp32r<-128x1024 f32 x1
303.87 1.79 DVE L1438 TENSOR_TENSOR raw_lo<-raw,raw_hi 128x512 fp32r<-128x512 f32 x1
305.59 0.68 DVE L1577 TENSOR_TENSOR act_lo<-bank,act_hi 128x512 fp32r<-128x512 f32 x1
```

and the transposes:

```profile
306.41 0.63 PE L551 MATMUL bank<-ident,resid 128*128 128x128 f32 x4 [1.33 <-DVE act_lo L1577]
```

POOL's sums begin at 297.91 and so reach into DVE's rests, which lose 1.0 and 1.1 us. `ln_lo` (`L1577`), for which the transposes wait, comes that much later. This cause is read from the timeline. e8 shows only what the wait costs, by taking the transposes out of its way.

- **Joins at 0 missed unit 21.** The cover of the joins is a full `down`. Unit 20 has the `down` of the narrow unit 19, half as long, and product 5 of unit 21 waits 1.05 us and its `down` 0.26.
- **The narrow unit kept the stall that it was given.** The wait for `sums_rest` behind `gate_second`:

```profile
454.24 1.59 DVE L1475 TENSOR_TENSOR cu<-cu,sg 128x512 f32<-128x512 f32 x1
455.76 2.30 DVE L1446 TENSOR_TENSOR pair_lo<-pair_raw,pair_hi 128x1024 fp32r<-128x1024 f32 x1
```

```profile
458.12 0.39 PE L544 MATMUL bank<-t_hi,pair_hi 128*128 128x256 f32 x1 [1.79 <-DVE pair_lo L1446]
```

- **The step from the profile to the median failed.** I added 2.0 us, since the profiled run of the kernel before stood 2.0 under a median of three. Later medians of the same kernel were 588.07, 588.10 and 587.48 (19, 13 and 9 runs), so that it was most likely an ordinary run and the three were high. The changed kernel's profiled run stood 1.4 over its median. Of the 5.6 us by which the forecast was high, 3.4 are this and 2.3 the leftover.

## What to carry to other kernels

A second engine that runs a fixed list just behind the first is worth relieving even at 80% load: here 36 us off its list, with an order to suit, took 20 us off the units, and three short instructions put back into each unit took nearly all of it away again. When a step is moved to another engine, what decides is the order around it: look for independent work to stand between the new producer and its consumer (here one product of 1.41 us over a copy of 0.58, without which 3.5 us of the gain are left), and measure the slack by repeating the step. Don't read a duration beside a contended port as the time for which it blocks the other engine, since half of it may be its own wait.

## What the runs showed of the hardware

- **A half-speed stretch that two kernels with the same waits don't share.** Behind the waits of unit 19 the changed kernel runs 3.4 us at the lower level. Its window (clock in the third column from the end):

```profile
459.60:463.10 3.50, 3.50 (x10) 2.68 (x10) 1.65 (x3) 3.50 (x6) 2.00 (x2) 0.51 0.00 0
```

and that of e10:

```profile
459.70:463.20 3.50, 3.50 (x16) 2.87 (x16) 1.57 (x2) 3.50 (x6) 2.11 (x2) 1.00 0.00 0
```

e10 has waits of 0.6, 1.8 and 0.4 us ahead of it there, where the changed kernel has 0.6, 1.95 and 0.4. It starts 16 matmuls in a window in which the other starts 10. The stretch was there in both profiles of the changed kernel and in e8, and not in e4, e10, e11 and e12. The size of the waits doesn't tell them apart: e11, without it, has 0.3, 2.0 and 0.4. e2 and e6 had one like it later (at 486.6 and 480.9 us), and e3, e5 and e7 none in the units. It costs 1.6 us: the same `down` takes 7.16 us with it and 5.56 in e10. What tips it stays open.

- **ScalarE's copy from one bank to another is at most 3% shorter than one into SBUF.** For 128x512 fp32 it takes 582 ns. In the same kernel the two copies into SBUF take 595 and 598 on average, but the old `p1_copy` into SBUF took 582 too. The Trainium skill (ScalarE: Activation LUTs, in its tip on ScE→PSUM) calls PSUM the quicker destination. The trace agrees at most by 13 to 16 ns.
